# Decay tables and triangle made on the chip, and another order of loads and projections at the start

**Profiler page.** The page is one execution under the profiler, slowest core; times in us unless marked ns, Lnnn a source line. Parts: engine busy times, 40 slices in busy tenths (PEclk is TensorE's granted clock), DMA queues, the critical chain, the costliest instruction groups (busy, mean ns, idle before and its releaser), DMA issues.

```text
span 202.5 us, 8433 instructions; the slowest of 8 cores (198.5 to 202.5 us)
## 1 busy us (share of the span) xinstructions
PE 186.4 (92%) x3611; PEld 160.5 (79%) x3611; DVE 135.0 (67%) x417; ACT 104.3 (52%) x260; POOL 35.2 (17%) x71
## 2 busy tenths in 40 slices
PE   7869999999999998999999999999999999599960
PEld 2458898888898887789988788888899878399960
DVE  2655677787777988854685677655685888825552
ACT  3343567766755463675344446644236366349620
POOL 1022112332214320101130122111220102200011
PEclk9996999999999999999999999999999999969996
DMA  4961332162000000000000000000000000000011
GB/s 107 141 244 35 104 114 70 58 170 60 3 3 3 3 3 5 0 3 5 3 5 0 3 3 29 3 5 3 3 0 3 5 29 0 3 2 0 0 31 31
DMA packets 4839, 6.55 MB, mean 32 GB/s; under 512 B 576, under 2 KB 2752, under 8 KB 4800
## 3 DMA queue, kind: packets, MB, share of 16 engines
q1 hardware_dynamic: 4800, 5.98, 11.1%
HBM read 5.45 MB, written 0.52 MB: 30 GB/s over the span
## 4 chain that ended last, share of the span: by engine, by line
PE 74%; DVE 8%; ACT 5%; issue 5%; DMA 5%; SPq 1%; POOL 1%; POOLq 0%; DVEq 0%; ACTq 0%
PE ps L302 10%; PE ps L344 9%; PE ps L303 9%; PE ps L403 7%; PE ps L331 6%; PE ps L391 6%; PE ps L362 5%; PE ps L301 5%; DMA kkv<-w_qk 5%; PE ps L451 4%; PE ps L371 4%; PE ps L475 2%; PE ps L378 1%; PE ps L348 1%; PE ps L318 1%
## 5 line engine op out<-in xcount | busy, mean ns | idle before, releaser
L794 DVE TENSOR_TENSOR pm<-ps,table 128x512 f32<-128x512 f32 x32 | 22.1, 690 | 4.4 <-PE ps L403 3.7
L845 POOL TENSOR_TENSOR root<-ve,minus_half 128x2 f32<-128x2 f32 (+1 forms) x18 | 12.1, 670 | 68.8 <-DVE ve L691 45.0
L784 DVE TENSOR_TENSOR pds<-pds,table 128x128 f32<-128x128 f32 x32 | 9.5, 296 | 19.2 <-ACT pds L609 19.1
L801 DVE TENSOR_TENSOR wt<-ps,table 128x512 f32<-128x512 f32 x32 | 21.8, 681 | 0.0
L609 ACT ACTIVATE pds<-ps 128x320 f32<-128x320 f32 (+1 forms) x32 | 13.5, 421 | 16.1 <-PE ps L348 11.0
L344 PE MATMUL ps<-pm,kkv 128*32 128x128 f32 x512 | 21.1, 283 | 0.0
L866 POOL TENSOR_TENSOR kkv<-kkv,table 128x256 f32<-128x256 f32 x16 | 10.5, 654 | 51.6 <-ACT kkv L546 50.2
L546 ACT ACTIVATE kkv<-ps 128x512 f32<-128x512 f32 x16 | 9.5, 597 | 15.5 <-PE ps L303 15.5
L344 PEld LDWEIGHTS ps<-pm,kkv 128*32 128x32 f32 x512 | 12.3, 110 | 6.2 <-issue 5.8
L302 PE MATMUL ps<-gel_lo,wh_hi 128*128 128x256 f32 x64 | 15.9, 290 | 0.5 <-DVE xt_lo L724 0.5
L391 PE MATMUL ps<-qs,kt 32*128 32x128 f32 x256 | 16.1, 321 | 0.0
(11 more groups left out here) (124 smaller groups left out, 512.2 us busy)
## 6 DMA issues: line engine op xcount, KB each, us to landing
kkv<-w_qk SPq DMA_DIRECT2D x2, 256.0 KB, 6.5
kkv<-w_kv SPq DMA_DIRECT2D x2, 256.0 KB, 7.8
gel<-w SPq DMA_DIRECT2D x2, 256.0 KB, 9.3
pre<-h SPq DMA_DIRECT2D x2, 256.0 KB, 2.8
oe<-h SPq DMA_DIRECT2D x2, 256.0 KB, 3.1
x<-h SPq DMA_DIRECT2D x2, 256.0 KB, 2.6
out<-outt SPq DMA_DIRECT2D x4, 128.0 KB, 2.2
table<-tables SPq DMA_DIRECT2D x1, 384.0 KB, 10.0
```

Source lines behind the costliest of these rows:

```text
L794: tt(pm[:, n % 2], a_v, lower, ALU.mult).then_inc(s_m, 1)
L801: tt(wt[:, n % 2], w_v, lower, ALU.mult).then_inc(s_wt, 1)
L845: tt(root[:, i, cs], ve[:, i, cs], minus_half[:, cs], ALU.pow).then_inc(s_root[name], 1)
```

**Old kernel.**

| what | value |
|---|---|
| median of 3 runs | 203.49 us (202.67 to 204.13) |
| the profiled execution's own time | 204.41 us |
| its span, slowest core (core 3) | 202.5 us |
| spans of the 8 cores | 198.5 to 202.5 us |
| granted TensorE clock of core 3, mean | 0.975 |

**Reference program.**

```python
x = x + layernorm(attention(layernorm(x), Wq, Wk, Wv, Wo))
x = x + layernorm(ffn(layernorm(x)))
# attention, for each of 16 heads, with states S_K, C, G of 32x32:
#   C_prev = 0.99 * C
#   G   = 0.99 * G   + k_t outer (k_t @ C_prev)
#   S_K = 0.99 * S_K + k_t outer k_t
#   C   = C_prev     + q_t outer v_t
#   o_t = q_t @ (S_K @ C - G)
# ffn: h = silu(x W1 s) * (x W2 s); gelu(h H1 s); gelu(h H2 s); W3 s
```

**Modification.**

`kappa_row` and `gain` are no longer loaded: one row of 1024 numbers (4 KB) is loaded by ScalarE's queue, TensorE spreads each half of it over 128 partitions by a product with a row of ones, and ScalarE copies the two results to SBUF. `tri` is made by VectorE, which compares `kappa_row` with a column of the small table. The loads are now, in this order: unit 0's x, weight piece 0, the small table, pieces 1 to 3, and unit 1's x. Unit 0's projections are spread over slots -1 to 2, with qk of group 1 ahead of kv of group 0, and unit 1's qk and kv of group 0 and qk of group 1 start a slot later, as do its first norm and transpose. The warm-up products are fewer, and VectorE does its splits, unit 1's moments and unit 0's q scaling in another order.

```diff
+FIRST_PROJ = (0, 0, 0, 1, 2, 2, 3, 3)
+SECOND_LATER = {LN1: 2, XT: 2, PROJ: 2, PROJ + 1: 1, PROJ + 2: 1}
...
-            return FIRST_SLOT + 2 + max(0, (off - PROJ) // 2 - 1)
-    if u == 1 and off in (LN1, XT, PROJ):
-        off += 1
+            return FIRST_SLOT + 2 + FIRST_PROJ[off - PROJ]
+    if u == 1:
+        off += SECOND_LATER.get(off, 0)
...
-    return sorted(out, key=lambda f: f[1] == "xt")
+    return sorted(out, key=lambda f: (f[1] == "xt", f[0:2] == (0, "kv")))
...
-WARM_START, WARM_XT, WARM_NORM = 16, 4, 7
+WARM_START, WARM_XT, WARM_NORM = (5, 7), 1, 7
...
-TABLES = [("ident", P), ("kappa", NC), ("eps_t", NC), ("tri", P), ("kappa_row", T), ("gain", T)]
+TABLES = [("ident", P), ("kappa", NC), ("eps_t", NC), ("below", 1)]
...
+def decay_rows():
+    k = DECAY ** -np.arange(T, dtype=np.float64)
+    return np.concatenate([k, 1.0 / k]).reshape(1, 2 * T).astype(np.float32)
...
             sp.dma_start(x_all[:, 0], x[:, 0]).then_inc(s_x0, 16)
             sp.dma_start(raw[0][1], raw[0][0]).then_inc(s_raw[0], 16)
-            sp.dma_start(ident, tables[:, 0:P]).then_inc(s_ident, 16)
-            sp.dma_start(raw[1][1], raw[1][0]).then_inc(s_raw[1], 16)
-            sp.dma_start(table[:, P:FIRST_TABLES], tables[:, P:FIRST_TABLES]).then_inc(s_table, 16)
+            sp.dma_start(table[:], tables).then_inc(s_table, 16)
+            for n in (1, 2, 3):
+                sp.dma_start(raw[n][1], raw[n][0]).then_inc(s_raw[n], 16)
             sp.dma_start(x_all[:, 1], x[:, 1]).then_inc(s_x1, 16)
-            for n in (2, 3):
-                sp.dma_start(raw[n][1], raw[n][0]).then_inc(s_raw[n], 16)
-            sp.dma_start(table[:, FIRST_TABLES:], tables[:, FIRST_TABLES:]).then_inc(s_table2, 16)
...
+            def spread_decay(i):
+                mm(ps_f[(X_BANK, OT_BANK)[i]], ones_row[:], decay_row[:, i * T:(i + 1) * T], start=True, stop=True).then_inc(s_spread, 1)
...
                     if kind == "xt" and u == 0:
+                        spread_decay(1)
                         keep_warm(WARM_XT)
...
-            keep_warm(WARM_START)
-            pe.wait_ge(s_ident, 16)
+            keep_warm(WARM_START[0])
+            pe.wait_ge(s_decay, 16)
+            spread_decay(0)
+            keep_warm(WARM_START[1])
+            pe.wait_ge(s_table, 16)
...
+            def spread_copy(i):
+                act.wait_ge(s_spread, i + 1)
+                fn((kappa_row, gain)[i], ps_f[(X_BANK, OT_BANK)[i]], ACT.Copy).then_inc(s_decays, 1)
+
+            act.dma_start(decay_row[:], decays).then_inc(s_decay, 16)
+            spread_copy(0)
             high_half(0)
...
                     if f == (0, "xt", 0):
                         high_half(1)
+                    if f == (0, "qk", 1):
+                        spread_copy(1)
...
                 if slot == 0:
-                    dve.wait_ge(s_table, 16)
+                    dve.wait_ge(s_tri, 1)
                 i0, i1, i2 = (item(slot, lag) for lag in range(3))
                 for norm in norms(slot):
-                    if slot != 0:
+                    if slot != 1:
                         moments(*norm)
                 if slot == 1:
-                    dve.wait_ge(s_table2, 16)
+                    dve.wait_ge(s_decays, 2)
...
                 if slot == 0:
+                    low_half(2)
                     low_half(3)
+                if slot == 1:
+                    moments(*norms(1)[0])
...
                 for f in fills(slot):
-                    if f[1] == "qk" and f[0]:
+                    if f[1] == "qk":
                         fill(*f)
...
                     if f == (0, "xt", 0):
+                        dve.wait_ge(s_table, 16)
+                        dve.wait_ge(s_decays, 1)
+                        ts(tri, kappa_row[:, 0:P], below, None, ALU.is_ge).then_inc(s_tri, 1)
                         low_half(1)
-                    if f == (0, "qk", 0):
-                        moments(*norms(0)[0])
-                        low_half(2)
```

More of the change, by code:

```diff
@@ L124, in sums_up_to, with build @@
     return 2 * NG * b + min(max(k + 1 - NG, 0), 2 * NG)
-TABLES = [("ident", P), ("kappa", NC), ("eps_t", NC), ("tri", P), ("kappa_row", T), ("gain", T)]
-FIRST_TABLES = P + 2 * NC + P + TU
+TABLES = [("ident", P), ("kappa", NC), ("eps_t", NC), ("below", 1)]
 def constants():
     k = DECAY ** -np.arange(T, dtype=np.float64)
-    r, t = np.arange(P)[:, None], np.arange(P)[None, :]
     tok_kappa = k.reshape(NC, P).T
-    out = {"tri": (r <= t).astype(np.float64), "gain": np.broadcast_to(1.0 / k, (P, T)), "kappa_row": np.broadcast_to(k, (P, T)),
-           "kappa": tok_kappa, "eps_t": EPS * tok_kappa ** 4, "ident": np.eye(P)}
+    out = {"kappa": tok_kappa, "eps_t": EPS * tok_kappa ** 4, "ident": np.eye(P), "below": tok_kappa[:, 0] * DECAY ** 0.5}
     return np.concatenate([out[n].reshape(P, w) for n, w in TABLES], 1).astype(np.float32)
-def build(nc, x, w_qk, w_kv, w_o, w_1, w_2, h_1, h_2, w_3, scales, f_3, tables, out):
+def decay_rows():
+    k = DECAY ** -np.arange(T, dtype=np.float64)
+    return np.concatenate([k, 1.0 / k]).reshape(1, 2 * T).astype(np.float32)
+def build(nc, x, w_qk, w_kv, w_o, w_1, w_2, h_1, h_2, w_3, scales, f_3, tables, decays, out):
     with ExitStack() as ctx:
@@ L164, in build @@
             at += width
-        ident, kappa, eps_t, tri, kappa_row, gain = (view[n] for n, _ in TABLES)
+        ident, kappa, eps_t, below = (view[n] for n, _ in TABLES)
+        decay_row, ones_row = sb("decay_row", [1, 2 * T]), sb("ones_row", [1, P])
+        kappa_row, gain, tri = sb("kappa_row", [P, T])[:], sb("gain", [P, T])[:], sb("tri", [P, P])[:]
         low_top, flag, held = sb("low_top", [P, 2 + 2 * NM]), sb("flag", [1, 1]), sb("held", [P, 1])
@@ L199, in build @@
         f_2 = [b.rearrange("p (n t) -> p n t", n=2) for b in ps_f]
-        s_ident, s_table, s_scale, s_last = sem("ident_loaded"), sem("tables_loaded"), sem("scales_loaded"), sem("output_weights_loaded")
-        s_table2 = sem("late_tables_loaded")
+        s_table, s_scale, s_last = sem("tables_loaded"), sem("scales_loaded"), sem("output_weights_loaded")
+        s_decay, s_spread, s_decays, s_tri = sem("decay_row_loaded"), sem("decays_spread"), sem("decays_copied"), sem("tri_made")
         s_hi, s_split = sem("weights_hi"), sem("weights_split")
@@ L313, in turn_qd @@
                 pe.wait_ge(s_pdc, n + 1)
+                if n == 0:
+                    pe.wait_ge(s_decays, 2)
                 if n >= 2:
@@ L767, in _ @@
             nc.vector.memset(ones[:], 1.0)
+            nc.vector.memset(ones_row[:], 1.0)
             nc.vector.memset(warm[:], 0.0).then_inc(s_set, 1)
@@ L818, in _ @@
                 for f in fills(slot):
-                    if (f[1] != "qk" or f[0] == 0) and f[0:2] != (U - 2, "h1"):
+                    if f[1] != "qk" and f[0:2] != (U - 2, "h1"):
                         fill(*f)
                     if f == (0, "xt", 0):
+                        dve.wait_ge(s_table, 16)
+                        dve.wait_ge(s_decays, 1)
+                        ts(tri, kappa_row[:, 0:P], below, None, ALU.is_ge).then_inc(s_tri, 1)
                         low_half(1)
-                    if f == (0, "qk", 0):
-                        moments(*norms(0)[0])
-                        low_half(2)
                 for n in pieces_of_slot(slot - 1):
@@ L889 @@
         "f_3": np.broadcast_to(a["ffn_w3_s"][None, :], (P, D)),
-        "tables": constants(),
+        "tables": constants(), "decays": decay_rows(),
     }
```

**Outcome.** The kernel now needs 2.4% more time.

The kernel became slower: 208.02 us median (207.13 to 209.59) against 203.37 us for the kernel before, a ratio of 1.0239 with a 95% interval of 1.0197 to 1.0281.

A forecast was written before the change was run, and what follows sets the result against it. The prediction took TensorE, busy 92% of the span, as the bound, with its idle time mostly in the first twenty microseconds and at the end. It summed 2.0 + 1.5 + 1.0 - 0.7 = 3.8 us to 199.8 us, between 197.8 and 202.6.

The forecast's parts named there:

- a start that has idle time: Opening: two spreads on TensorE, two evictions on ScalarE and one VectorE comparison fit beside idle time; within 0.7 us taken back.
- VectorE's crowding: Slots 1 to 3: VectorE must do masks, splits and unit 1's norm closer together; part of 0.7 us taken back.
- TensorE's wait of 1.97 us for weights: After the first scores end at 12.63 us, TensorE waits for late q/k weights; removing this counted as 2.0 us.
- the stretch at clock 0.66: TensorE at 15 to 20 us, slowed after the pause; cost about 1.7 us, of which 1.5 us was to be gained.
- The step of 1.0 us for shorter pauses: Around the opening wait: the first product no longer waits for projections, so pauses shorten, gaining about 1 us.
- The way to slower that was named: VectorE's queue holds masks of items 0 and 1, TensorE pauses, clock falls longer: about 205.8 us; over 1% slower: 0.05.
- fewer bytes stood ahead of the weights: Opening load queues: about 320 KB fewer ahead of the q/k weights, worth 2.7 us at roughly 118 GB/s, an estimate.
- the forecast's sum: Whole kernel: gains of 2.0, 1.5 and 1.0 us less 0.7 make 3.8 us, giving 199.8 us.

**Why the prediction was wrong.**

The main cause of the outcome (208.02 us against 203.37, where 199.8 was forecast) is TensorE's clock. The decay row is spread by two fp32 products that read one row; with them in the opening, TensorE comes up to 2.4 GHz at 9.6 to 14.8 us and not at 4.6 to 7.2, so the opening products, the transposes and the first projections take twice as long. It was shown with tables loaded from HBM and two unread products at the places of the spreads: with one row 206.94 us, with 128 rows 203.96 us, nothing else changed. With the tables loaded and no such products at all the kernel took 204.09 us, 1.0029 of before (0.9985 to 1.0073).

The clock is not the only way in which the spreads can cost. With all sixteen warm-up products ahead of the first spread, the clock was up at 4.2 to 7.4 us, and stayed up on five of the 8 cores, and the kernel still took 207.80 us: the first spread then ran at 6.3 to 7.9 us and not at 3.6, ScalarE copied its result ahead of splitting the first weights, and the first projection started at 9.8 to 11.4 us.

- The step that failed first: the two spreads, their two copies and the comparison, set beside "a start that has idle time" and priced at 0.7 us together with VectorE's crowding. In its place the runs showed 3.9 us for them and the changed warm-up (208.02 less 204.09). TensorE had no idle time to give up to the transpose: its warm-up products were what brought the clock up, and they ended at 6.56 us, with unit 0's transpose at 6.57. Two spreads of 2.07 us each stood in line, one of them between the transpose and the first projection, which moved from 8.0 to 11.2 us.
- The step that TensorE's wait of 1.97 us for weights, and the stretch at clock 0.66 behind it, would be won back: both went, but they were worth little. They belonged to core 3 of the profiled execution. On four of the eight cores of the kernel before TensorE had no pause over 0.6 us at that place, on the others 0.80, 1.23 and 1.77; no other core fell to the low clock there. Core 3 ended at 202.5 us and the next at 201.6, and that one had a pause of 0.80: with every such pause won on every core, it would have set the time at 200.8, an estimate, 1.7 us less in that execution. The forecast took 3.5 us for them.
- The step of 1.0 us for shorter pauses, as item 0's first product behind the mask no longer waits for projections: that product did come earlier. With only the new order, and tables loaded as before, its copy stood at 13.2 to 14.4 us against 15.4 to 18.7. By item 4 it was at 30.2 to 31.3 against 29.3 to 32.4; by medians of the cores it was 2.2 us ahead at item 0 and 0.9 us behind at item 4. The work moved out of the opening has to be done by slots 3 and 4, which hold two projections each in place of one, and in between TensorE waited 1.6 us for VectorE. In the time, that order alone made no difference that can be measured.
- VectorE's crowding was named, and mis-sized. Unit 1's moments were put into slot 1 behind the mask and two weight splits, so the norm, item 1's P and D and then q came late, and TensorE waited 1.56 us near 23.5 us on all 8 cores. With the moments moved to the end of slot -1 the pause shrank to under 0.4 us, and item 1 to item 2 took 4.2 us in place of 5.9; the kernel took 206.74 us. In slot -1 VectorE stood idle for 2.7 us.
- The way to slower that was named (VectorE's masks late, several pauses, the clock falling, 205.8 us) had VectorE's part right, and the clock's not: the clock did not fall behind pauses, it came up late, on seven of the 8 cores at 13.8 to 14.8 us, though TensorE was busy without a pause.
- That fewer bytes stood ahead of the weights is so, and it paid nothing: ScalarE took up the third weight piece, for which the kernel before had waited until 12.85 us, at 15.87 us directly behind other work, with no wait for the transfer. (That piece is the second half of the q/k weights, not a quarter; and the forecast's sum, taken from 203.49 us, gives 199.7 and not 199.8. Neither matters here.)

The Trainium skill, "TensorE: Matmul & The Clock Gate", Part 1, says that the gate goes by how busy the array has recently been, and calls the warm-up a budget of time, not a number of matmuls. Here TensorE was as busy in the kernel with unread one-row products as in the one with 128 rows (3.76 us of the first 5 on all 8 cores of both), and the clock came up at 8.1 to 14.9 us with one and at 4.2 to 6.8 us with 128, so being busy was not all that told here; where the page and this differ, the measurement decides. The Trainium skill, "TensorE: Matmul & The Clock Gate", "Wait — 56ns, not 53.3ns?", puts back-to-back matmuls of 512 columns at 426.7 ns cold and 215.7 ns warm; the starts of the seven warm-up products, 0.43 us apart in the kernel after, agree with the first.

Not separated: the 1.1 us by which the kernel after (208.02 us) stands above the one with unread one-row products (206.94 us). Their intervals overlap. The row's own path through ScalarE shows nothing by item 0: on the cores whose clock came up at 13.8 us or later, item 0 came at 17.4 to 17.7 us in the first (seven cores) and at 17.3 to 17.7 in the second (four cores). About 0.5 us of it can be seen in the traces, from item 12 to item 31, which take 97.6 us on every core of the kernel after and 97.0 to 97.2 with tables loaded; why was not tried. Nor was the new order tried together with the tables loaded and the moments early.

**What to carry to other kernels.**

Before work is put onto an engine "with idle time", ask what that engine's present work is for: the warm-up products of an opening are there for the clock, and products of one row in their midst can undo them. Before a wait is priced from the slowest core, look for it on the other cores; if most don't have it, its removal is worth little more than the distance to the next core. And when a step of a slow engine is moved later to let a transfer pass, look for the slot in which its result is waited for, here unit 1's norm in front of the P and D of item 1.

**What the runs showed of the hardware.**

- One fp32 product of 1x512 against 1x128 costs TensorE no less than one of 128 rows: its two records take 2.07 us at the low clock and 1.12 us at the high one, with 128 rows 1.91 to 2.07 us and 1.02 us. But the clock came up at 8.1 to 14.9 us with two of one row in the opening, and at 4.2 to 6.8 us with two of 128 rows, on 8 cores each. With sixteen full products ahead it came up at 4.2 to 7.4 us, and on 3 of 8 cores fell again at 9.9 to 10.8 us, right behind two one-row products of 1.12 us each; on the other five it stayed up behind the same products.
- The record of the granted clock reads 1.00 for 5 to 10 us of the kernel after, where warm-up products come 0.43 us apart, which is 1.2 GHz: ahead of its first entry (14.8 us on core 3) a 1.00 says nothing. The Trainium skill, "TensorE: Matmul & The Clock Gate", "Seeing it yourself", warns that such records have been unreliable and should be cross-checked; the durations in the timeline do that here.
- A 4 KB load issued at 0.72 us was there by 3.6 us on all cores. The same 4 KB issued at 2.43 us, behind x and the first weights, was waited for until 5.5 to 7.6 us.
